# Expert weights of an MoE layer: from resident tiles indexed by PE to a ring of four filled from DRAM

### Which function is being tuned?

```python
x = x + layernorm(attn(layernorm(x)))      # 16 heads of 8, q and k RMS-normed, softmax, Wproj, bias
x = x + layernorm(ffn(layernorm(x)))

def ffn(x):                                # E=8 experts, DE=352 hidden, K=2 chosen per token
    y = x * rsqrt(mean(x * x) + 1e-6) * rms_w
    vals, idx = top_k(y @ gate_w.T, 2)
    w_full = scatter(softmax(vals), idx)   # (tokens, 8), zero where not chosen
    up, gate = y @ W1[e], y @ W2[e]        # for each expert e
    h = silu(up) * gate                    # 352 wide
    return x + sum_e (h @ W3[e].T) * w_full[:, e]
```

### Which lines change?

The split W1 and W2 weights are laid out expert by expert in one SBUF tensor, then stored once to a DRAM tensor `w_rows`; the centred W3 is stored to `w3_rows`. From then on the first half of that SBUF tensor is a ring of four places for a tile's W1 and W2 halves (352 KB) and the second half a ring of four for its W3 (192 KB). SP reads the expert number and issues two loads for each tile, in the slot two before it (`LEAD`), into place n % 4, once tile n - 4 has been contracted. PE waits for both loads ahead of `up` and then uses fixed addresses. SP's transposing loads of the rows are issued in three consecutive slots in place of one, and for the last batch they begin two slots later (12 for 10).

```diff
 STORES = 4
 
 SPLITS = 8
+
+RING = 4
+LEAD = 2
 SPLIT_AT = (1, 2, 3, 9, 10, 11, 12, 13)
 
 UNITS = G * T
@@ -48,7 +51,7 @@
 BESIDE = {"oT3": 2, "norm3": 3, "aT": 3, "proj": 4, "z": 5, "x1": 6, "mid": 6, "v": 7, "vT": 8, "y": 8,
           "logits": 9, "choose": 9, "rank": 10, "rows": 10, "send": 11, "weights": 12, "load": 14}
 ALONE = {"oT3": 1, "norm3": 1, "aT": 2, "proj": 2, "z": 3, "x1": 4, "mid": 4, "v": 5, "vT": 6, "y": 6,
-         "logits": 7, "choose": 7, "rank": 8, "rows": 8, "send": 9, "weights": 10, "load": 10}
+         "logits": 7, "choose": 7, "rank": 8, "rows": 8, "send": 9, "weights": 10, "load": 12}
 
 AHEAD_BESIDE, AHEAD_ALONE = {"vT", "logits", "rank"}, {"aT", "vT"}
 HEADS = {6: 0, 10: 1, 14: 2}
@@ -174,6 +177,8 @@
 
 
 def layers(nc, x, wqkv, wproj, bproj, q_scale, k_scale, gate_wT, rms_w, w1T, w2T, w3T, out):
+    w_rows = nc.dram_tensor("w_rows", (E, P, 4 * DE), F16, kind="Internal").ap()
+    w3_rows = nc.dram_tensor("w3_rows", (E, P, len(PARTS) * C), F32, kind="Internal").ap()
     y_rows = nc.dram_tensor("y_rows", (ROWS, 2 * C), F16, kind="Internal").ap()
     o_rows = [nc.dram_tensor(f"o_rows{n}", (ROWS, C), F32, kind="Internal").ap() for n in range(2)]
     with ExitStack() as ctx:
@@ -203,8 +208,8 @@
 
         room = sb("room", [P, 2 * E * DE])
         w_raw = room[:, :].rearrange("p (n m) -> p n m", n=2)
-        w_hi = sb("w_hi", [P, 2, E * DE], F16)
-        w_lo = sb("w_lo", [P, 2, E * DE], F16)
+
+        w_split = sb("w_split", [P, E, 2, 2, DE], F16)
         w3_sb = sb("w3_sb", [P, E, len(PARTS), C])
         w3_sum = sb("w3_sum", [P, E, len(PARTS)])
         w3_mean = sb("w3_mean", [P, E, len(PARTS)])
@@ -350,6 +355,9 @@
         s_mask, s_rows, s_tiles = sem("mask_ready"), sem("rows_ready"), sem("tiles_ready")
         s_gap, s_e2 = sem("gap_ready"), sem("e2_ready")
         s_sent = sem("rows_sent")
+        s_w3pad = sem("w3_rest_zero")
+        s_wrows = sem("split_weights_stored")
+        s_wtile = [sem(f"tile_weights{j}_in") for j in range(RING)]
         s_ysT = [sem(f"ysT{c}_in") for c in range(len(PIECES))]
 
         s_up, s_gate, s_tanh, s_act, s_hid, s_dn, s_evac, s_evac_act = (
@@ -370,6 +378,11 @@
 
         def o_place(n):
             return scores_ps[:, 2 + n % 2, 0:C] if n >= TURNS else ug_ps[:, 1, W:W + C]
+
+        def w3_of(n):
+
+            return w_split[:, RING + n % RING, :, :, :].rearrange("p n s m -> p (n s m)").bitcast(F32)[
+                :, 0:len(PARTS) * C].rearrange("p (c m) -> p c m", m=C)
 
         def wait_evacuated(eng, n):
 
@@ -432,15 +445,15 @@
                         stack[:, t, :, :, :, :, :].rearrange("p q h a d c -> p (q h a d c)")
                     ).then_inc(s_qkT[t], 16)
 
-            def rows_in(b):
-                sp.wait_ge(s_sent, 16 * K * T * (b + 1))
-                if b == 0:
-                    sp.wait_ge(s_split, SPLITS)
-                if b >= 2:
-                    sp.wait_ge(s_gate, (b - 1) * TILES)
-                for c, (i, end) in enumerate(zip(PIECES, PIECES[1:] + (TILES,))):
-                    r = slice(i * P, end * P)
-                    sp.dma_start_transpose(ysT[:, b % 2, :, r], y_rows[r, :]).then_inc(s_ysT[c], 16)
+            def rows_in(b, c):
+                if c == 0:
+                    sp.wait_ge(s_sent, 16 * K * T * (b + 1))
+                    if b == 0:
+                        sp.wait_ge(s_split, SPLITS)
+                    if b >= 2:
+                        sp.wait_ge(s_gate, (b - 1) * TILES)
+                r = slice(PIECES[c] * P, (PIECES + (TILES,))[c + 1] * P)
+                sp.dma_start_transpose(ysT[:, b % 2, :, r], y_rows[r, :]).then_inc(s_ysT[c], 16)
 
             def rows_out(b, j):
                 wait_evacuated(sp, TILES * b + min(4 * j + 4, TILES))
@@ -451,6 +464,24 @@
                 sp.dma_start(o_rows[b % 2][i.start * P:i.stop * P, :].rearrange("(i p) c -> p i c", p=P),
                              o_tiles[:, i, :]).then_inc(s_stored, 16)
 
+            def tile_weights(g):
+
+                b, i = tile_at(g)
+                n = b * TILES + i
+                if i == 0:
+                    sp.wait_ge(s_tiles, b + 1)
+                e = sp.value_load(tile_e[0:1, b, i:i + 1], min_val=0, max_val=E - 1)
+                if n >= RING:
+                    sp.wait_ge(s_dn, n - RING + 1)
+                else:
+                    sp.wait_ge(s_wrows, 32)
+                sp.dma_start(w_split[:, n % RING, :, :, :].rearrange("p n s m -> p (n s m)"),
+                             w_rows[bass.ds(e, 1), :, :].rearrange("e p m -> p (e m)")
+                             ).then_inc(s_wtile[n % RING], 16)
+                sp.dma_start(w3_of(n).rearrange("p c m -> p (c m)"),
+                             w3_rows[bass.ds(e, 1), :, :].rearrange("e p m -> p (e m)")
+                             ).then_inc(s_wtile[n % RING], 16)
+
             def store(b):
                 for n, ts in enumerate(finish_groups(b)):
                     sp.wait_ge(s_result, FINISHED[b] + n + 1)
@@ -459,11 +490,22 @@
 
             for g in range(SLOTS):
                 p, s, att, post, prep = stage(g)
+                if g == UNITS:
+                    sp.wait_ge(s_split, SPLITS)
+                    sp.dma_start(w_rows.rearrange("e p m -> p e m"),
+                                 w_split[:, :, :, :, :].rearrange("p e n s m -> p e (n s m)")).then_inc(s_wrows, 16)
                 if s == (14 if p == 0 else 9) and prep is not None:
                     stack_in(prep)
-                b = batch_at("load", g)
-                if b is not None:
-                    rows_in(b)
+                if g == START[0] - LEAD - 2:
+                    sp.wait_ge(s_w3c, 4)
+                    sp.wait_ge(s_w3pad, 1)
+                    sp.dma_start(w3_rows.rearrange("e p (c m) -> p e c m", m=C), w3_sb[:, :, :, :]).then_inc(s_wrows, 16)
+                if tile_at(g + LEAD) is not None:
+                    tile_weights(g + LEAD)
+                for c in range(len(PIECES)):
+                    b = batch_at("load", g - c)
+                    if b is not None:
+                        rows_in(b, c)
                 done = tile_at(g - 2)
                 if done is not None and (done[1] % 4 == 3 or done[1] == TILES - 1):
                     rows_out(done[0], done[1] // 4)
@@ -747,46 +789,45 @@
                                     skip_group_check=True)
                 ins.then_inc(s_pv, 1)
 
-            def expand(n, which, e):
+            def expand(n, which):
                 b, i = divmod(n, TILES)
                 dst = (up_bank(n), gate_bank(n))[which]
                 for c, (first_row, rows) in enumerate(PARTS):
-                    at = bass.ds(e * DE + first_row, rows)
-                    for s, (w, y) in enumerate(((w_hi, 0), (w_hi, 1), (w_lo, 0))):
-                        ins = pe.matmul(dst[0:rows, c * P:(c + 1) * P], w[:, which, at],
+                    for s, (w, y) in enumerate(((0, 0), (0, 1), (1, 0))):
+                        ins = pe.matmul(dst[0:rows, c * P:(c + 1) * P],
+                                        w_split[:, n % RING, which, w, first_row:first_row + rows],
                                         ysT[:, b % 2, y, i * P:(i + 1) * P],
                                         start=c == 0 and s == 0, stop=s == 2, skip_group_check=True)
                 ins.then_inc((s_up, s_gate)[which], 1)
 
-            def up(n, e):
+            def up(n):
                 b, i = divmod(n, TILES)
                 if n == 0:
-                    pe.wait_ge(s_split, SPLITS)
                     pe.wait_ge(s_w3c, 4)
                     for k in (1, 2):
                         pe.wait_ge(s_free[k], LAST_USES[k])
                 if i in PIECES:
                     pe.wait_ge(s_ysT[PIECES.index(i)], 16 * (b + 1))
+                pe.wait_ge(s_wtile[n % RING], 2 * 16 * (n // RING + 1))
                 if before_in_turn(n):
                     pe.wait_ge(s_act, before_in_turn(n))
                 if turn_of(n):
                     pe.wait_ge(s_exp, B * UNITS)
-                expand(n, 0, e)
-
-            def gate(n, e):
+                expand(n, 0)
+
+            def gate(n):
                 if before_in_turn(n):
                     pe.wait_ge(s_hid, before_in_turn(n))
                 if not turn_of(n) and n:
                     pe.wait_ge(s_evac, min(n, TURNS))
-                expand(n, 1, e)
-
-            def contract(n, e):
+                expand(n, 1)
+
+            def contract(n):
                 pe.wait_ge(s_hid, n + 1)
                 if n >= TURNS + 2:
                     pe.wait_ge(s_evac_act, n - 1 - TURNS)
                 for c, (first_row, rows) in enumerate(PARTS):
-                    w3 = w3_sb[0:rows, bass.ds(e, 1), c, :].rearrange("p a c -> p (a c)")
-                    ins = pe.matmul(o_place(n), hid[0:rows, n % HR, c * P:(c + 1) * P], w3,
+                    ins = pe.matmul(o_place(n), hid[0:rows, n % HR, c * P:(c + 1) * P], w3_of(n)[0:rows, c, :],
```

(31 more changed lines are left out.)

### What did one profiled run look like?

The page is one execution under the profiler, slowest core; times in us unless marked ns, Lnnn a source line. Parts: engine busy times, 40 slices in busy tenths (PEclk is TensorE's granted clock), DMA queues, the critical chain, the costliest instruction groups (busy, mean ns, idle before and its releaser), DMA issues. The chain is left out here.

```text
span 358.2 us, 7795 instructions
## 1 busy us (share of the span) xinstructions
PE 278.9 (78%) x2514; PEld 164.9 (46%) x2514; DVE 218.4 (61%) x681; ACT 199.4 (56%) x230; POOL 138.0 (39%) x148
## 2 busy tenths in 40 slices
PE   7238867768688799988999998979798999999300
PEld 5033211113222366555556555544777676676300
DVE  7858399393749957564434756684497674447233
ACT  2236989879958968757667766653332232222100
POOL 4241219214848132707317121650257734301271
PEclk9757999999969999999999999989999999999855
DMA  7942000600061501351611101142211263210211
GB/s 234 370 89 79 0 0 2 118 0 2 1 133 46 112 2 29 44 107 47 145 34 51 39 2 31 38 109 55 67 36 42 82 120 104 66 31 16 74 52 30
DMA packets 48772, 23.64 MB, mean 66 GB/s; under 512 B 30176, under 2 KB 47456, under 8 KB 48480
## 3 DMA queue, kind: packets, MB, share of 16 engines
q1 hardware_dynamic: 46688, 18.95, 21.5%
q0 software_dynamic: 2048, 4.20, 3.9%
HBM read 8.00 MB, written 8.06 MB: 45 GB/s over the span
## 5 line engine op out<-in xcount | busy, mean ns | idle before, releaser
L892 ACT ACTIVATE probs<-scores,shift 128x2048 f32<-128x2048 f32 x64 | 126.0, 1968 | 29.6 <-PE scores L733 28.4
L745 PE MATMUL o_acc<-probs,v_ext 128*32 128x512 f32 x512 | 70.8, 626 | 1.2 <-ACT oT L899 1.2
L756 PE MATMUL up_gate<-room,w_hi 128*128 128x128 f16 x540 | 64.0, 225 | 8.1 <-DVE o_tiles L1254 5.2
L756 PEld LDWEIGHTS up_gate<-room,w_hi 128*128 x540 | 39.2, 106 | 48.2 <-issue 42.8
L756 PE MATMUL up_gate<-room,w_lo 128*128 128x128 f16 (+1 forms) x270 | 54.9, 220 | 0.0
L562 POOL DMA_INDIRECT room<-o_rows,row_no x32 | 30.8, 962 | 46.9 <-DMA o_rows<-o_tiles 38.7
L906 ACT ACTIVATE th<-up_gate 128x384 f32<-128x384 f32 x45 | 22.0, 489 | 44.7 <-PE up_gate L756 44.7
L550 POOL DMA_INDIRECT y_rows<-y_split,row_no x32 | 31.4, 981 | 31.8 <-DVE row_no L1210 23.2
L1245 DVE TENSOR_TENSOR hid<-act,up_gate 128x384 f32<-128x384 f32 x45 | 24.9, 554 | 29.1 <-DVE act L1236 12.1
L733 PE MATMUL scores<-qkT 32*128 32x512 f16 x256 | 25.7, 391 | 20.0 <-ACT probs L892 18.4
L733 PEld LDWEIGHTS scores<-qkT 32*128 32x128 f16 x256 | 6.5, 91 | 51.9 <-ACT probs L892 43.0
(11 more groups left out here) (208 smaller groups left out, 420.5 us busy)
## 6 DMA issues: line engine op xcount, KB each, us to landing
o_rows<-o_tiles SPq DMA_DIRECT2D x12, 256.0 KB, 2.3
room<-in_w1T SPq DMA_DIRECT2D x1, 1408.0 KB, 7.0
room<-in_w2T SPq DMA_DIRECT2D x1, 1408.0 KB, 10.0
w_sb<-in_w3T SPq DMA_DIRECT2D x2, 512.0 KB, 12.2
y_rows<-o_tiles SPq DMA_DIRECT2D x1, 960.0 KB, 5.2
stream<-in_x SPq DMA_DIRECT2D x1, 768.0 KB, 5.7
o_rows<-o_tiles SPq DMA_DIRECT2D x4, 192.0 KB, 2.1
out_dram<-squares SPq DMA_DIRECT2D x3, 256.0 KB, 2.3
```

The costliest lines, as they stand in the source:

```text
L745: ins = pe.matmul(o_ps[32 * j:32 * j + 32, 0, :], v_ext[:, b % 2, m * H + 4 * g + j, :], probs[:, u % 2, j, :], start=m == 0, stop=m == T - 1,
L756: ins = pe.matmul(dst[0:rows, c * P:(c + 1) * P], w[:, which, at], ysT[:, b % 2, y, i * P:(i + 1) * P], start=c == 0 and s == 0, stop=s == ...
L892: act.activation(probs[:, u % 2, :, :], scores_ps[:, :, :], ACT.Exp, bias=shift[:, :]).then_inc(s_exp, 1)
```

### How fast was the old version?

| what | before |
|---|---|
| time, median of 3 runs (lowest to highest) | 354.88 us (353.87 to 360.47) |
| profiled execution, its own time / its span | 360.0 us / 358.2 us |
| mean granted TensorE clock | 0.934 |
| PE busy | 278.9 us (78%) |
| DVE busy | 218.4 us (61%) |
| ACT busy | 199.4 us (56%) |
| POOL busy | 138.0 us (39%) |
| DMA moved | 23.64 MB, mean 66 GB/s |

### What was expected?

PE was taken to bound the kernel from first expert tile to last. 9 us beside attention plus 6 in the alone slots minus 4 for queued loads gave 11 us, 355 to 344 us, range 329 to 360.

### Faster or slower?

Change in run time: +6.5%.

The changed kernel is slower. Its median is 381.9 us (376.37 to 384.79, 4 runs) against 356.86 us (353.87 to 360.47, 4 runs) for the kernel before; the ratio is 1.065, with an interval of 1.040 to 1.090. The prediction had 344 us and at most 360.

A forecast was written before the change was run, and what follows sets the result against it.

The forecast's parts named there:

- PE's register instructions cost time, and the change removes all of this: On PE: reading an expert number takes 0.30 us, and `up`, `gate` and `contract` each form addresses; fixed addresses remove this.
- PE's floor: Alone slots: PE's own work needs near 2 x 0.61 + 0.74 + 0.2 = 2.2 us a slot, where one lasted 2.8.
- 9 us gained beside attention: Slots beside attention: about one of two expansions and a little else gets shorter, 0.3 us in each of 30 slots.
- A slot cannot be shorter than 2.6 us in the alone stage, 6 us gained: Alone slots: two hold one load (3.9 us), `up` and `contract`, so 2.6 us each, against 2.8; 0.2 x 30 gained.
- against it I set 4 us for loads that queue behind the transposes, SP's waits in program order, and the W3 store just ahead of the first tile: SP's queue and the first tile: these delays together were taken to cost 4 us, subtracted from the gains.
- The strongest way to a slower time: loads of 5.5 us in the alone stage, 368 us: Alone slots: loads sharing DMA engines make slots 3.4 us, 18 us more over 30; slower by over 2% had chance 0.19.

### Why was the prediction wrong?

The main cause of the slowdown is the 120 weight loads that the change adds, 33 MB over 60 tiles, and the place in which SP issues them. With every load left out and PE's fixed addresses kept, a kernel that no longer computes the layer took 340.1 us; with them it takes 381.9, where the kernel before took about 356. So the change earns about 16 us on PE and pays about 42 us for the loads. The price is paid in three ways, and the runs show each (a "step" is the lateness against the kernel before that is added where a batch of experts begins; it shows in the `contract` of the tile named):

- Ahead of the first tile PE waited 7.9 us for its weight loads, which SP could issue only when the store of the centred W3 had landed. With W3 centred and stored earlier the wait was 1.9 us.
- At the joints between batches SP issues, in its program's order, transposes, weight loads and row stores, and with the added traffic a transpose holds it for a median of 2.4 us instead of 1.5. VectorE then waited 9.26 us, and once 6.48 us, for a row store whose data had long been ready. Issuing just those two stores ahead of the loads, with no byte less, removed 12.4 of the 14.7 us of steps at tiles 16 and 31 in the trace, and a quarter of the bytes in the same order removed 10.2 of them. With those two stores first and W3 stored early, the ratio to the kernel before fell from 1.065 to 1.021.
- In the slots that run alone, each load starts only when the `contract` four tiles back frees the place, lands 3 to 4 us later, and the `up` waits for it. A fifth place, added to those two edits, brought the ratio from 1.021 to 1.000.

Point by point:

- "PE's register instructions cost time, and the change removes all of this": right, and undersized in the alone stage. Without loads an `up` of nine matmuls issued in 0.50 us, where I had taken 0.61 from the best one I saw, and the whole slot came down to 1.73 us, where I had put PE's floor at 2.2.
- "9 us gained beside attention": right in size. The changed kernel gained 3.7 us from tile 0 to 15 and 5.7 us from tile 16 to 30, together 9.4. That gain was not worth its size at the end: even in the kernel with no loads, 4.5 us of the 9.7 gained between tiles 0 and 30 came at tiles 27 to 30, just ahead of a joint where the kernel before had waits of its own.
- "A slot cannot be shorter than 2.6 us in the alone stage, 6 us gained": the loop was the right mechanism and its bound nearly the measured one. Where it ran undisturbed, two slots took 5.31 us, which is 2.66 us a slot (start and us to landing of two loads that follow one another in the chain of waits of the changed kernel):

```profile
325.81 3.18 DMA w_split<-w_rows
...
331.12 3.29 DMA w_split<-w_rows
```

  But the floor was taken for the time. Average slots were 3.0 us between tiles 32 and 42 and again between 46 and 57, against 2.9 and 2.8 before, so the 6 us were a loss of 3. Other loads of this chain took up to 3.7 us from the second issue alone (3.9 with the two stores first and W3 stored early), and after long waits PE ran at the lower of its two clocks.
- **The step that failed** is "against it I set 4 us for loads that queue behind the transposes, SP's waits in program order, and the W3 store just ahead of the first tile". It measured 9.6 us at tile 0, 5.7 at tile 16, 9.0 at tile 31 and 6.8 around tile 44, 31 us in all. Of the 36 us between the 11 us gained that I forecast and the 25 us lost in the traces, 27 are this term and 9 the alone slots. I had named the queue but asked only when loads arrive. I did not ask which other transfer of the same queue somebody waits for; the row store was such a one, and its lateness stops VectorE first, and PE by way of it.
- "The strongest way to a slower time: loads of 5.5 us in the alone stage, 368 us": the sign came true but by another way. In the chain of waits of the changed kernel the alone loads landed in 2.8 to 3.7 us.

The Trainium skill, page "DMA: Bandwidth & Descriptors", section "Anatomy of one DMA — SWDGE (gpsimd) path", says that a semaphore wait happens on the sequencer that issues the transfer and that the DMA engines only consume their queues. The trace agrees: SP issued the first transpose of batch 3 at 304.43 us, 0.01 us after the scatter for which it waited had landed, and the weight load behind it in SP's program went out only at 306.46. The same section's fit for transfers issued by GpSimd, 2.0 us plus bytes over 436 GB/s, gives as an estimate 3.3 us for a tile's 544 KB; the chain of the changed kernel has 2.8 to 3.7 us from SP's issue of the second load.

At the change from batch 2 to 3, around tile 44, the step was 6.8 us in the changed kernel, 6.4 with the two stores first and W3 stored early, and 5.2 even with no loads. What holds SP there is GpSimd's scatter of batch 3's rows: its last part took 4.62 us to land in the changed kernel and 2.24 with no loads, and in both SP issued the first transpose within 0.02 us of it. The change also places these transposes two slots later in SP's program, but in neither trace was that what the first of them waited for. With no loads PE had come there sooner than GpSimd and waited 5.8 us for the rows. With the loads, the weight loads behind the transposes in SP's program came late as well. In both kernels the slots behind the wait ran at a granted clock of 0.50.

What stays open: how much of the 18 us that still separate the kernel with five places from the one without loads is bytes and how much is latency. With a quarter of the bytes and four places the kernel took 355.3 us and its alone slots 2.4 to 2.5 us, with loads in the chain that mostly landed in 1.9 us; with five places and all bytes they took 2.5 to 2.6 us, and loads in the chain took 4.5 and 5.0 us. So it looks as if both have a part. A lead of three slots was not tried, nor the transposes put back to their earlier place.

### What carries over to other kernels?

When transfers are added to a queue, list every transfer already issued there, with who waits for it, and place the new ones behind those that free a buffer; a store can be as urgent as a load. A ring's depth is read from the loop that it closes (place free, issue, landing, use, free again): divide its length by the slots that it spans, and take the result for the least a slot can last, not for its likely length. Moving register instructions off the bounding engine can pay (here about 16 us of 356), but data that used to be resident then has a price of its own, which is best measured by a run without it.

### What did the runs show of the hardware?

- A DMA_TRANSPOSE holds SP longer while other traffic runs: a median of 1.5 us in the kernel before (1482 ns) and 2.4 us (2360 ns) in the changed one. The two transposes issued just behind the 1536 KB store of W3 took 5.81 us together, and 2.71 us where that store was issued earlier.
- With addresses formed from a register, nine 128x128 fp16 matmuls took 0.85 us; with fixed addresses they issued in 0.50 us, both at a granted clock of 1.00. Reading one number into a register took 0.27 us on SP and 0.30 us on PE.
- The granted clock fell to the lower level of 1.2 GHz after PE had waited. In the changed kernel PE idled for 7.9 us ahead of tile 0's `up`, and the stretch behind it ran at 0.50 (columns: stretch, length; busy us and count on PE, PEld, DVE, ACT, POOL; granted clock, DMA share, GB/s; the second stretch follows PE's waits between 306 and 315 us):

```profile
129.50:133.00 3.50, 3.50 (x26) 2.80 (x26) 0.55 (x1) 2.28 (x2) 0.00 (x0) 0.50 1.11 254
...
315.00:322.00 7.00, 5.87 (x40) 5.56 (x41) 2.71 (x7) 1.26 (x3) 0.00 (x0) 0.50 0.92 248
```

  Nine matmuls of an `up` took 1.12 us there and 0.68 us elsewhere. A long wait thus costs more than its own length. Not every wait did: after waits of 2.01 and 1.05 us, at 301.86 and 304.81 us, the nine still took 0.68 us.
